# Row stores cut into two transfers of 112 and 13 partitions, and a second buffer for the coefficient rows of a graph kernel

**Profile.** How to read it: one execution, slowest core, us unless ns; L and a number is a source line. 1 busy time by engine, 2 the same in 40 slices (tenths; PEclk the granted TensorE clock), 3 DMA queues, 4 the chain that set the end, 5 groups by cost and what they waited for, 6 DMA issues and landing times. The chain is left out here.

```text
span 1681.9 us, 25776 instructions
## 1 busy us (share of the span) xinstructions
PE 1222.9 (73%) x5882; PEld 855.3 (51%) x5882; DVE 1217.9 (72%) x3211; ACT 951.7 (57%) x3701; POOL 997.2 (59%) x888
## 2 busy tenths in 40 slices
PE   1767776677777666767764998999893877777785
PEld 0656665466665555656552555556561433333342
DVE  4887886877777777777853988888882756655664
ACT  1676675688888888877861666666661211212111
POOL 7555545767766666767605544454504677777774
PEclk9898888788877789777786999999996978888887
DMA  4354443344555445554436777767774656665662
GB/s 112 71 104 103 96 102 98 105 141 146 153 151 148 144 142 147 147 143 138 135 111 201 248 247 241 257 221 252 248 242 125 229 176 207 210 202 173 212 203 53
DMA packets 190958, 276.89 MB, mean 165 GB/s; under 512 B 46677, under 2 KB 152016, under 8 KB 184514
## 3 DMA queue, kind: packets, MB, share of 16 engines
q1 hardware_dynamic: 124834, 117.21, 24.7%
q10 hardware_dynamic: 19680, 126.98, 21.0%
q0 software_dynamic: 46400, 32.22, 8.9%
HBM read 198.40 MB, written 77.85 MB: 164 GB/s over the span
## 5 line engine op out<-in xcount | busy, mean ns | idle before, releaser
L1039 PE MATMUL bank<-scaled,wt 128*128 128x500 f32 x800 | 407.2, 631 | 16.3 <-DVE scaled L1364 16.3
L902 PE MATMUL bank<-ident,nd 125*128 125x125 f32 x1200 | 228.5, 326 | 183.6 <-DVE nd L1164 163.9
L652 POOL DMA_INDIRECT gat<-tab,nowidx x200 | 303.7, 1519 | 91.5 <-POOL nowidx L540 45.7
L534 POOL DMA_INDIRECT gat<-in_x,nowidx x200 | 255.0, 1275 | 144.7 <-DVE x1e L1325 92.1
L1364 DVE TENSOR_TENSOR scaled<-fe,coefb 128x1000 f32<-128x1000 f32 x200 | 236.9, 1195 | 142.2 <-PE bank L1039 112.7
L902 PEld LDWEIGHTS bank<-ident,nd 125*128 125x128 f32 x1200 | 165.2, 167 | 241.7 <-DVE nd L1164 121.2
L722 ACT ACTIVATE sq_d<-bank 125x128 bf16<-125x128 f32 x800 | 209.3, 275 | 120.8 <-PE bank L918 112.0
L1039 PEld LDWEIGHTS bank<-scaled,wt 128*128 128x128 f32 x800 | 149.5, 208 | 125.8 <-issue 79.2
L743 ACT ACTIVATE fd<-bank,ln 128x500 f32<-128x500 f32 x200 | 152.4, 763 | 61.1 <-PE bank L902 59.9
L722 ACT ACTIVATE sq_e<-bank 125x128 bf16<-125x128 f32 x300 | 77.7, 269 | 185.0 <-PE bank L907 180.9
L1169 DVE SCALAR_TENSOR_TENSOR zd<-fd 128x500 f32<-128x500 f32 x200 | 134.6, 674 | 55.4 <-ACT fd L743 55.4
(11 more groups left out here) (145 smaller groups left out, 2209.3 us busy)
## 6 DMA issues: line engine op xcount, KB each, us to landing
coefb<-coef_dram ACTq DMA_DIRECT2D x50, 2000.0 KB, 10.4
out<-outr SPq DMA_DIRECT2D x100, 250.0 KB
xin<-in_x ACTq DMA_DIRECT2D x96, 250.0 KB
tab<-ne SPq DMA_DIRECT2D x50, 250.0 KB
tab<-ye SPq DMA_DIRECT2D x50, 250.0 KB
own_dram<-fo SPq DMA_DIRECT2D x50, 250.0 KB, 10.2
own<-own_dram SPq DMA_DIRECT2D x50, 250.0 KB
dstb<-in_dst_ext SPq DMA_DIRECT2D x25, 250.5 KB
```

The source lines that it names most:

```text
L534: pool.indirect_dma_start(out=gat[:, q, j, :], out_offset=None, in_=x, in_offset=bass.IndirectOffsetOnAxis(ap=nowidx[:, q, j:j + 1], axis= ...
L652: pool.indirect_dma_start(out=gat[:, q, j, :], out_offset=None, in_=tab, in_offset=bass.IndirectOffsetOnAxis(ap=nowidx[:, q, j:j + 1], axi ...
L902: t = nc.tensor.transpose(b[:, j * P:(j + 1) * P], rows[:, j, :], ident[0:P, 0:P])
L1039: nc.tensor.matmul(msg_bank[q][:, 0:GE], wt[:, l, 1 + b, :], scaled[:, b % NS, :], start=(b == 0), stop=(b == B1 - 1)).then_inc(m_mm, 1)
```

**Old kernel.**

| | before |
|---|---|
| time, median of 3 executions | 1684.58 us (1668.07 to 1693.44) |
| the profiled execution: its time, its span | 1684.38 us, 1681.9 us |
| PE, DVE, ACT, POOL busy, share of the span | 73%, 72%, 57%, 59% |
| mean busy share of the 16 DMA engines from 345 to 600 us (pass A) | 0.50 |
| bytes moved | 276.89 MB |

**Task.**

```python
edge_index = stack([src, dst])
h = relu(layernorm(x))
# per relation r of 5: x_r = h @ Ws[r] + bs[r]; mean over edges of type r into dst; 128 columns kept
x = x + L0_gnn(h, Ws, bs, edge_index, edge_type_5)
h = relu(layernorm(x))
def rgcn(x, weight, comp, root, bias):          # 16 relations over 8 bases
    W = einsum('rb,bio->rio', comp, weight)
    m = einsum('ni,rio->nro', x, W)[src, et]
    m = m / max(count of edges with this (et, dst), 1)
    return segment_sum(m, dst, N) + x @ root + bias
# two of them, each with a layer norm (gain and bias) and a leaky relu of slope 0.1
x = x + L1_gnn(h, edge_index, edge_type_16, ...)
```

**Patch.** Stores of tiles with 125 partitions go through `store_rows`, which issues two transfers, for partitions 0 to 111 and 112 to 124; their semaphores then count 32 for each store in place of 16. It holds for the stores of `outr`, `ne`, `ye`, `x1e` and `ne2`. `coeft` has two halves with a semaphore each, and the store of a group's coefficients is issued in the next iteration of pass A, ahead of the first store of `out`, the last one after the pass. Loads stay as they are, and so do the stores of `fo` (128 partitions).

```diff
+WIDE = 112
+MOVED = 32
...
-        coeft = sb("coeft", [R1, GE])
+        coeft = sb("coeft", [R1, 2, GE])
...
-        st_coef = sem("st_coef")
+        st_coef = [sem("st_coef0"), sem("st_coef1")]
...
+            def store_rows(to, rows, done):
+                sp.dma_start(to[0:WIDE], rows[0:WIDE]).then_inc(done, 16)
+                sp.dma_start(to[WIDE:P], rows[WIDE:P]).then_inc(done, 16)
+
             def store_out(item):
                 n, _, par, _, r = item
                 sp.wait_ge(d_out, n + 1)
-                sp.dma_start(dense_rows(out, n), outr[:, par, :, :]).then_inc(d_st[par], 16)
+                store_rows(dense_rows(out, n), outr[:, par, :, :], d_st[par])
...
             def store_sources(i, k, q):
                 sp.wait_ge(s_norm[q], k + 1)
-                sp.dma_start(rows_of(tab1, E, i), ne[:, :, :]).then_inc(st_ns, 16)
+                store_rows(rows_of(tab1, E, i), ne[:, :, :], st_ns)
...
+            def store_coefs(i, q):
+                sp.wait_ge(coef_ready, i + 1)
+                sp.dma_start(coefs_of(i, 0, R1).rearrange("(r e) -> r e", e=GE), coeft[:, q, :]).then_inc(st_coef[q], 16)
 
             def pass_a(i, k, q):
...
                 sp.wait_ge(s_yn, i + 1)
-                sp.dma_start(rows_of(tab2, E, i), ye[:, :, :]).then_inc(st_zs, 16)
+                store_rows(rows_of(tab2, E, i), ye[:, :, :], st_zs)
                 sp.wait_ge(t_x1[q], k + 1)
-                sp.dma_start(rows_of(x1_dram, 0, i), x1e[:, :, :]).then_inc(st_x1, 16)
+                store_rows(rows_of(x1_dram, 0, i), x1e[:, :, :], st_x1)
                 if not is_last(i):
                     store_sources(*ahead(i, k, q))
+                if type(i) is not int or i > 0:
+                    store_coefs(i - 1, 1 - q)
                 store_out(last)
                 sp.wait_ge(t_norm, i + 1)
-                sp.dma_start(rows_of(tab1, 0, i), ne2[:, :, :]).then_inc(st_nt, 16)
+                store_rows(rows_of(tab1, 0, i), ne2[:, :, :], st_nt)
                 sp.wait_ge(dve_const, 1)
                 sp.wait_ge(t_h, i + 1)
                 sp.dma_start(grp(own1_dram, i, GE), fo[:, :]).then_inc(st_h, 16)
                 store_out(last1)
-                sp.wait_ge(coef_ready, i + 1)
-                sp.dma_start(coefs_of(i, 0, R1).rearrange("(r e) -> r e", e=GE), coeft[:, :]).then_inc(st_coef, 16)
 
             each_group(sp, pass_a, 3)
+            store_coefs(NG - 1, 0)
...
                 sp.wait_ge(m_yn, i + 1)
-                sp.dma_start(rows_of(tab2, 0, i), ye[:, :, :]).then_inc(st_zn, 16)
+                store_rows(rows_of(tab2, 0, i), ye[:, :, :], st_zn)
...
-                    reuse(act, st_ns, 16 * i)
+                    reuse(act, st_ns, MOVED * i)
...
-                        reuse(act, st_coef, 16 * i)
-                        bring(coeft[:, :], coef_bank[0:R1, 0:GE], coef_turned, n, coef_ready, ACT.Copy)
+                        reuse(act, st_coef[q], 16 * k)
+                        bring(coeft[:, q, :], coef_bank[0:R1, 0:GE], coef_turned, n, coef_ready, ACT.Copy)
...
-                    reuse(dve, d_st[par], h * 16)
+                    reuse(dve, d_st[par], h * MOVED)
```

More of the change, by code:

```diff
@@ L484, in _ @@
             sp.wait_ge(st_z, 16 * NG)
-            sp.wait_ge(st_x1, 16 * NG)
+            sp.wait_ge(st_x1, MOVED * NG)
             load_own(own2_dram, 0, 0)
@@ L655, in gather_m @@
                     ).then_inc(g_s[q], 16)
-            pool.wait_ge(st_ns, 16 * NG)
-            pool.wait_ge(st_nt, 16 * NG)
+            pool.wait_ge(st_ns, MOVED * NG)
+            pool.wait_ge(st_nt, MOVED * NG)
             pool.wait_ge(t_x1[0], uses(0))
@@ L670, in _ @@
             each_four(pool, pass_b, 2, 7)
-            pool.wait_ge(st_zs, 16 * NG)
-            pool.wait_ge(st_zn, 16 * NG)
+            pool.wait_ge(st_zs, MOVED * NG)
+            pool.wait_ge(st_zn, MOVED * NG)
             def scatter(i, k, q):
@@ L692, in _ @@
             for par in range(2):
-                pool.wait_ge(d_st[par], 16 * (NI // 2))
+                pool.wait_ge(d_st[par], MOVED * (NI // 2))
             def pass_c(i, k, q):
@@ L812, in pass_a @@
                     elif (kind, j) == ("G", 5):
-                        reuse(act, st_nt, 16 * i)
+                        reuse(act, st_nt, MOVED * i)
                         normalize(ne2, x1e, mv_t, t_rs, n, t_norm)
@@ L859, in next_coefs @@
                     load_coefs(i + 2, q, l)
-            act.wait_ge(st_coef, 16 * NG)
+            for q in range(2):
+                act.wait_ge(st_coef[q], 16 * uses(q))
             load_coefs(0, 0, 0)
@@ L1323, in pass_a @@
                         dve.wait_ge(t_mean, n)
-                        reuse(dve, st_x1, 16 * i)
+                        reuse(dve, st_x1, MOVED * i)
                         v.tensor_tensor(x1e[:, :, :], gat[:, q, TG:2 * TG, :], mean[:, :, :], ALU.add
@@ L1327, in pass_a @@
                         inverse(mv_y, s_sd1, n, s_rs1)
-                        reuse(dve, st_zs, 16 * i)
+                        reuse(dve, st_zs, MOVED * i)
                         scale_rows(ye, E1, mv_y, s_yn)
@@ L1385, in edge_rows @@
                     if l == 0:
-                        reuse(dve, st_zn, 16 * i)
+                        reuse(dve, st_zn, MOVED * i)
                     scale_rows(ye, E2, mv_y, m_yn)
@@ L1416, in two_halves @@
                     each_four(dve, one, 2, 7)
-            dve.wait_ge(st_zs, 16 * NG)
+            dve.wait_ge(st_zs, MOVED * NG)
             dve.wait_ge(st_h, 16 * NG)
             two_halves(ORDER_B, 0)
-            dve.wait_ge(st_x1, 16 * NG)
-            dve.wait_ge(st_zn, 16 * NG)
+            dve.wait_ge(st_x1, MOVED * NG)
+            dve.wait_ge(st_zn, MOVED * NG)
             dve.wait_ge(st_z, 16 * NG)
```

**Estimate beforehand.** It took pass A to be bound by SyncE's queue, backed up by a few full DMA engines, with ScalarE the next limit. 35 us of waits plus 9 us at pass A's end gave 1684.6 - 44 = 1640 us, range 1606 to 1670.

**After the run.** Change in run time: -3.0%.

| | before | after |
|---|---|---|
| time, median | 1679.69 us (4 executions, 1668.07 to 1693.44) | 1623.23 us (4 executions, 1620.47 to 1631.4) |
| ratio, 95% interval | | 0.9702 (0.9656 to 0.9747) |
| the profiled execution: its time, its span | 1684.38 us, 1681.9 us | 1622.74 us, 1620.8 us |

The kernel is 3.0% faster. The ratio comes from the executions in the faster of the program's two states alone, so it is not the quotient of the two medians, which are 56 us apart. The first view is the queue of SyncE after the change in pass A, a bit more than one iteration (start, duration, line, transfer). It answers to the earlier trace rows; L378 and L379 are the wide and the narrow part of each store.

A forecast was written before the change was run, and what follows sets the result against it.

The forecast's parts named there:

- The long issues: Pass A, SyncE's queue: two stores taking 4.44 and 4.03 us to issue, against 0.40 us with room, read as backed-up transfers.
- a mean DMA share of 0.48: Pass A: 16 DMA engines busy only 0.48 on average, read as uneven load, a few engines full and others idle.
- The counter-case: SyncE's queue: long issues are the cost of 500 short pieces; split adds 60 us, giving 1745 us; slower by over 2%: 0.05.
- half of 69.5 us of waits on stores: Pass A: VectorE's 32.0 and 11.3 us and ScalarE's 26.2 us of store waits removed, 35 us counted as gain.
- The prediction's floor: Pass A: ScalarE, busy 210.69 of 260 us, becomes the limit; at nine tenths busy 515 us would become 464 us.
- The end of pass A: End of pass A: estimated 9 us gain, where two backed-up issues of over 4 us each precede the last stores.
- the sum of 44 us: Whole kernel: 35 us of waits and 9 us at the end of pass A, taken from 1684.6 us.
- The coefficient buffer gives next to nothing: Coefficient rows' buffer: claimed to give next to nothing, with no us counted in the sum.

**Why the prediction was right in sum and wrong in place.**

**The cause.** A row store of 125 partitions ran on five DMA engines, as six increments of its semaphore show where a transfer of 128 partitions has 16. An estimate from the packets' times gives these five about 370 us of work in the 357.2 us of pass B, while the 16 together were busy 0.71. As 112 and 13 partitions the stores run on 16 and 13 engines. The store of ye, for which VectorE waited in pass B, then has landed 3.1 us after its issue and no more 12.2, TensorE is idle there for 8.3 us in place of 36.4, and pass B falls from 357.2 to 322.1 us. That is 35.1 of the 61 us between the two profiled executions, and the main part of the gain; in ratio the kernel took 0.9702 of the time (0.9656 to 0.9747), with medians of 1679.69 and 1623.23 us. That it is the spread over the engines and not the second transfer was shown by moving the cut: at 115 and 10, where the wide part runs on five engines again, the kernel took 1659.5 us with pass B at 351.2 us; at 100 and 25, with 10 and 5 engines, 1645.48 us with pass B at 329.2 us. For pass A, which went from 549.4 to 531.3 us, the spread is not shown to be the cause: with the coefficient buffer alone and every row store still on five engines it took 535.0 us.

**The long issues were read rightly.** The prediction took stores that needed 4.44 and 4.03 us to issue, where an equal one took 0.40, as a queue backed up by a few full engines, because a mean DMA share of 0.48 did not fit a full set. The semaphore's increments bear this out, and after the change no store takes over 1 us to issue in pass A. What the backlog cost was read wrongly: with the coefficient buffer alone the queue still spent 463 of 535 us on its issues, and pass A was as short as with the queue free (137 of 531 us) within the noise of such lengths. The counter-case, that a long issue is the price of 500 short pieces and the split adds 2.4 us per iteration for 1745 us, did not come: two issues of the same pieces take 0.7 us together, and the queue now rests between its groups of stores.

**Pass A was oversized.** The prediction counted half of 69.5 us of waits on stores, 35 us, in pass A. It gave 18.1 us in the profiled executions, and 9.8 us when held beside the other kernel that leaves pass A as it was (541.1 us). VectorE's waits for stores left, and its wait for ScalarE's roots grew from 42.2 to 70.5 us. The prediction's floor, ScalarE nine tenths busy, was worked out at 464 us for the 515 us from 345 to 860 us; for the whole pass it is 456.2/0.9 = 507 us, and the 531.3 us measured, with ScalarE 0.86 busy, stay above it. That the waits were worth little is seen from the kernel with the coefficient part alone: of the 69.5 us 6.9 were left, and the time only fell to 0.9956 (0.9911 to 1.0001).

**Pass B was left out, and gave the most.** The prediction placed the whole effect in pass A and counted nothing for pass B. That is the step that failed. It gave 35.1 us. The signs were there: VectorE waited 26.4 us for the store of ye and 9.7 us for loads of xin in pass B, TensorE, at the upper of its two levels there (0.98 granted of 2.4 GHz), was idle for 36.4 us of it, and the mean DMA share was 0.71. The issues on SyncE's queue were mostly short there (0.29 us for a store), which hid the load, though 8 of the 24 loads of own took 1 to 6 us to issue. A queue that mostly waits for its data to be computed shows little backlog, and its transfers land late all the same: the store of ye 12.2 us after its issue. After the change TensorE is busy 313.8 of 322.1 us, so pass B has little left to win in this way. Removing only the wait, with two buffers for the rows of ye and single stores, left pass B at 369.4 us and the kernel at 1.0086 of the time before; TensorE then waited 29.2 us for its loads of own, on the same engines.

**The end of pass A cannot be judged.** An estimate of 9 us stood there, and the stretch between the passes fell from 64.6 to 56.7 us, by 7.9. But it was 59.2 and 60.0 us in the two kernels whose row stores stayed single, so 2.5 to 7.9 us are the change's, within the noise.

**The total is right by luck.** Two misses of place, 17 us or more too much in pass A and 35 too little in pass B, partly cancel. So the sum of 44 us came near the 56 us between the medians, and the range of 1606 to 1670 us held.

**The coefficient buffer gives next to nothing** holds for the time beside the split, which without it took 0.9694 of the time before and with it 0.9702, the intervals over each other. By itself it took away nearly all of the waits that the prediction counted in pass A.

**What stays open.** In pass A either part alone is enough: 535.0 us with the coefficient buffer alone, 532.3 us with the split alone, and 531.9 us with the pass's four table stores left on five engines. Which of its waits then sets these 532 us was not tried; the longest that grew is VectorE's for ScalarE's roots. How much of pass A's 18.1 us is the change and how much a long pass in the one profiled execution of before is open too. That it is the same five engines each time is not seen in a row here, and the estimate of their load rests on it.

**What to carry to other kernels.**

Count, for each repeated transfer, how many DMA engines it uses (the increments of its semaphore tell), and estimate the packet times per engine for each pass; a mean share of 0.71 hid a set of engines that was about full here. A tile of 125 partitions can be cut into 112 and 13 for one more issue of about 0.35 us. The place to look for the gain is the pass in which the compute engine that sets the pace is nearly always busy and idle mostly behind such transfers, even where the queue's issues are mostly short. A row of long issues is a sign of the uneven load and no measure of what it costs: pass A had the longer backlog and gave less. A second buffer did not help here (1.0086 of the time): the wait moved to the next transfers that need the same engines.

**What the runs showed that was not expected.**

A transfer spread over all 16 engines is held up where five are full: an issue of fo (128 partitions) took 4.14 us in pass A before and 7.75 us in pass B of the kernel with two buffers, against 0.35 us after the change. In pass A, giving one small store of 16 partitions (31 KB) a second buffer and another place in the queue took VectorE's waits for the stores of out from 32.0 to 3.9 us, with hardly any time gained.
